# Rewritten set-up of three stages, and another split of PSUM banks in attention

## The diff under test

- Mamba: forward weights are issued by SyncE, backward weights and constants by ScalarE's queue, with a semaphore each; each direction's set-up waits for its own.
- Attention, first image: the rows are loaded, normed, turned, projected and stacked by halves; constants go through ScalarE's queue, the 72 stacking DMAs of both halves are shared by SyncE (queries) and ScalarE (keys); the rotary sums have two buffers in turn; V's products and the first maxima are put between the 96 first tiles, which wait for the first half alone.
- Attention, all images: the RMS norm's mean square is worked out on 25 numbers a row from the layer norm's, without the second square and reduction over 1600 elements. `MI` has two banks in turn; `ST` has two banks and not three.
- Experts: the weights come in three groups with a semaphore each, and are scaled in five pieces; the 24 remainder loads move from ScalarE's queue to SyncE's.

```diff
-    RING = 3
-    def ring(par, i, n):
-        return (par * n + i) % RING
+    MX_RING, ST_RING = 3, 2
+    def ring(par, i, n, size):
+        return (par * n + i) % size
...
-        ST = [ctx.enter_context(nc.psum_tensor(f"at_ST{k}", [P, 512], F32)) for k in range(RING)]
+        ST = [ctx.enter_context(nc.psum_tensor(f"at_ST{k}", [P, 512], F32)) for k in range(ST_RING)]
-        MI = ctx.enter_context(nc.psum_tensor("at_MI", [P, 512], F32))
+        MI = [ctx.enter_context(nc.psum_tensor(f"at_MI{k}", [P, 512], F32)) for k in range(2)]
...
                 def open_task(t, where):
-                    if where != "pro" or t.r > 0:
-                        pe.wait_ge(mi_r, t.read(0))
+                    pe.wait_ge(mi_r, t.free())
...
-                    k, d = ring(par, i, 2 * NSI), back(par, i, 2 * NSI)
+                    k, d = ring(par, i, 2 * NSI, ST_RING), back(par, i, 2 * NSI, ST_RING)
                     pe.wait_ge(e_r, 2 * g + hh - d + 1 + 4)
...
-                pe.wait_ge(stacked[0], 72 * 16)
-                for j, n in LEAD_TILES:
+                pe.wait_ge(consts_in, 64)
+                pe.wait_ge(half_stacked[0], PER // 2)
+                for at, (j, n) in enumerate(LEAD_TILES):
                     tile(0, 0, j, n)
-                turn_max(Task("pro", 0, "MT0"), "pro", 0, 0, 0)
+                    if FIRST_V <= at < FIRST_V + NB:
+                        value(at - FIRST_V)
+                    if at == FIRST_MT:
+                        turn_max(Task("pro", 0, 0, "MT0"), "pro", 0, 0, 0)
+                pe.wait_ge(half_stacked[1], PER // 2)
...
+                def stack_keys(half):
+                    for a in (0, 3, 5, 1, 4):
+                        stack_part(act, 0, half, a, "k", half_stacked[half])
+                    act.wait_ge(p_rest2, (4, NG)[half])
+                    stack_part(act, 0, half, 2, "k", half_stacked[half])
...
-                pe.wait_ge(w_loaded, wl)
                 for k in range(2):
+                    pe.wait_ge(w_loaded[k], (F_IN, B_IN)[k])
...
-        NL_SP, NL_ACT = 16 * 11, 16 * 28
+        FIRST, MAIN, RESTS = 16 * 6, 16 * 9, 16 * 24
...
-                dve.wait_ge(loaded, NL_SP + NL_ACT)
-                dve.tensor_scalar(wf[:], wf[:], ln2[:], None, ALU.mult).then_inc(scaled, 1)
+                dve.wait_ge(first_in, FIRST)
+                def scale_weights(a, z):
+                    dve.tensor_scalar(wf[:, a:z], wf[:, a:z], ln2[:], None, ALU.mult).then_inc(scaled, 1)
+                scale_weights(WR, NW)
```

More of the change, by code:

```diff
@@ L529, in carries, with load_weights, load @@
             return b * (U - 2) * S + u * S + n + 1
-        wl = 0
+        F_IN, B_IN = 16 * 13, 16 * 16
+        def load_weights(queue, k, z):
+            def load(dst, name, rows=None):
+                src = d[f"L0_attn_{z}_{name}"]
+                queue.dma_start(dst, src if rows is None else src[rows]).then_inc(w_loaded[k], 16)
+            in_rows = d[f"L0_attn_{z}_in_w"].rearrange("(x p) c -> p x c", x=2)
+            queue.dma_start(raw_in[k], in_rows).then_inc(w_loaded[k], 16)
+            load(raw_conv[k][:], "conv_w")
+            for r in range(3):
+                load(raw_bc[k][32 * r:32 * r + 32, :], "xproj_w", slice(4, 36))
+            load(raw_dtx[k][:], "xproj_w", slice(0, 4))
+            load(raw_dtw[k][:], "dt_w")
+            load(raw_out[k], "out_w")
+            load(a_log[k][:], "A_log")
+            for t, n in ((conv_b, "conv_b"), (dt_b, "dt_b"), (skip, "D")):
+                queue.dma_start(t[k][:], d[f"L0_attn_{z}_{n}"].rearrange("(p a) -> p a", a=1)).then_inc(w_loaded[k], 16)
         with nc.Block() as block:
@@ L607, in _ @@
                 load_g(0)
[L608 to L624, removed]
+                sp.dma_start(ident[:], d["ident"]).then_inc(w_loaded[0], 16)
+                load_weights(sp, 0, "f")
                 load_g(1)
@@ L1152, in prep_tasks @@
     def prep_tasks():
-        return [(f"T{i}", 1) for i in range(NTR)] + [x for g in range(NG) for x in ((f"Q{g}", 1), (f"R{g}", 1))] + [("V0", 1), ("V1", 1)]
+        out = []
+        for half, groups in ((0, range(4)), (1, range(4, NG))):
+            out += [(f"{'TU'[half]}{i}", 1) for i in range(NTR)]
+            out += [x for g in groups for x in ((f"Q{g}", 1), (f"R{g}", 1))]
+        return out + [("V0", 1), ("V1", 1)]
     def image_tasks(last):
@@ L1191, in attn_phase, with __init__, free @@
     class Task:
-        def __init__(self, where, b, name):
+        def __init__(self, where, b, par, name):
             if where == "pro":
-                (w, self.r), bw, self.b = PRO[name], 0, 0
-            else:
-                (w, self.r), bw, self.b = (END if where == "end" else IMG)[name], b * IMG_W + PRO_W, b * IMG_R + PRO_R
-            self.made, self.j = bw + (w + 1), int(name[-1])
+                (self.w, self.r, self.before), bw, self.b = PRO[name], 0, 0
+                self.bank = self.w % 2
+            else:
+                (self.w, self.r, self.before), bw, self.b = (END if where == "end" else IMG)[name], b * IMG_W + PRO_W, b * IMG_R + PRO_R
+                self.bank = (par * IMG_W + PRO_W + self.w) % 2
+            self.made, self.j = bw + (self.w + 1), int(name[-1])
         def read(self, n=1):
             return self.b + (self.r + n)
+        def free(self):
+            return self.b + self.before
     h2r = d["h2"].rearrange("b t c -> (b t) c")
@@ L1274, in attn_phase, with mi, stack_part @@
         y_r = sem("y_r")
-        nl = 0
+        WEIGHTS = 17 * 16
+        PER = 72 * 16
+        TA = [t1, E[0][0:QROWS, 0, :]]
+        TB = [t2, E[0][0:QROWS, 1, :]]
+        QK = [qk, E[1][0:QROWS, 0, :]]
+        QR = [qr, E[1][0:QROWS, 1, :]]
+        NORMS = (4 + 8, 4 + 16)
+        def mi(t):
+            return MI[t.bank]
+        def stack_part(queue, par, half, a, rows, done):
+            n = (HALF if half == 0 else NB - HALF) * P
+            t0 = half * HALF * P
+            if rows == "q":
+                for h in range(NH):
+                    queue.dma_start(QS[par][D * a:D * a + D, h, t0:t0 + n],
+                                    parts[half][QPART[a]][D * h:D * h + D, 0:n]).then_inc(done, 16)
+            else:
+                for kv in range(NKV):
+                    r = (NH + kv) * D
+                    queue.dma_start(KS[par][D * a:D * a + D, kv, t0:t0 + n],
+                                    parts[half][KPART[a]][r:r + D, 0:n]).then_inc(done, 16)
         with nc.Block() as block:
@@ L1314, in stack @@
                     sp.wait_ge(r_pool, gb * (3 * NG) + 3 * ng + 3)
-                    n = (HALF if half == 0 else NB - HALF) * P
-                    t0 = half * HALF * P
                     for a in range(6):
[L1318 to L1324, removed]
+                        stack_part(sp, par, half, a, "q", stacked[par])
+                        stack_part(sp, par, half, a, "k", stacked[par])
                 def maxima(task, par, j):
-                    sp.wait_ge(mi_r, task.read(2))
+                    sp.wait_ge(mi_r, task.read())
                     sp.dma_start(QS[par][96:97, :, 512 * j:512 * j + W[j]], m1[:, 0:W[j]]).then_inc(m_in, 16)
@@ L1351, in image @@
                             if e == MTS[j] + 1 and (j < NJ - 1 or not last):
-                                maxima(Task(where, b, f"MT{(j + 1) % NJ}"), par if j < NJ - 1 else 1 - par, (j + 1) % NJ)
+                                maxima(Task(where, b, par, f"MT{(j + 1) % NJ}"), par if j < NJ - 1 else 1 - par, (j + 1) % NJ)
                     store(where, b, par, NJ - 1)
[L1355 to L1358, removed]
+                for half, ng in ((0, 4), (1, NG)):
+                    sp.wait_ge(p_part0, ng)
+                    for a in range(3):
+                        stack_part(sp, 0, half, a, "q", half_stacked[half])
+                    sp.wait_ge(p_part1, ng)
+                    for a in range(3, 5):
+                        stack_part(sp, 0, half, a, "q", half_stacked[half])
+                    sp.wait_ge(p_rest2, ng)
+                    stack_part(sp, 0, half, 5, "q", half_stacked[half])
+                maxima(Task("pro", 0, 0, "MT0"), 0, 0)
+                sp.wait_ge(first_sums, 4)
                 with sp.Fori(0, B // 2 - 1) as i:
@@ new lines, in _, with open_first, turn_half @@
+                    pe.transpose(MI[0][:, 384 + 32 * half:416 + 32 * half], raw[0:32, 2, half, :], ident[0:32, 0:32])
+                pe.transpose(MI[0][:, 448:512], raw_o[:], ident[0:C, 0:C]).then_inc(su_pe, 1)
+                def open_task(t, where):
+                    pe.wait_ge(mi_r, t.free())
+                def open_first(t):
+                    if t.w >= 2:
+                        pe.wait_ge(mi_r, t.free())
+                def turn_half(half, i):
+                    t = Task("pro", 0, 0, f"{'TU'[half]}{i}")
+                    open_first(t)
+                    if i == 0:
+                        pe.wait_ge(first_norms, NORMS[half])
```

(141 more changed lines are left out.)

331 lines of the change are left out of this document (195 added, 136 removed).

## The computation

```python
h = _L0_tok_ref(x, ...)
h = jnp.concatenate([broadcast(cls_tok), h], axis=1)
h = h + _L0_attn_ref(_layernorm(h), ...)          # Mamba, forward and backward weights
h = h + _L0_ffn_ref(_layernorm(h), ...)           # the two stages below
...
h = _rmsnorm(x, ln1_w)                            # attention, 4 heads of 16, 2 key heads
q, k, v = h @ wq.T, h @ wk.T, h @ wv.T
q = q * cos + _rotate_half(q) * sin
k = k * cos + _rotate_half(k) * sin
scores = where(causal, q @ k.T / sqrt(16), -1e30)
x = x + (softmax(scores) @ v) @ wo.T
flat = _rmsnorm(x, ln2_w)                         # top 2 of 8 experts
out = sum_e weights[:, e] * ((silu(flat @ w1[e].T) * (flat @ w3[e].T)) @ w2[e].T)
```

## Baseline

| what | value |
|---|---|
| median time (three runs) | 7212.65 us (7212.13 to 7215.85) |
| profiled execution, its time | 7215.6 us |
| profiled execution, its span | 7213.7 us |
| busy share: PE, DVE, ACT, POOL | 89%, 78%, 56%, 43% |
| mean granted TensorE clock | 0.946 |
| Mamba stage: first own instruction, first input projection | 501.1 us, 529.2 us |
| attention stage: first DMA issue, first tile, first step | 3363.9 us, 3491.3 us, 3546.0 us |
| experts stage: first DMA issue, first use of the weights | 6083.7 us, 6103.3 us |
| 3700 to 5600 us: busy PE, DVE, ACT of 1900 us | 1731, 1507, 1125 us |
| 3500 to 3520 us: busy PE, DVE; granted clock | 19.3, 19.9 us; 0.50 |

### Profiler output for the unedited kernel

One profiled execution on the slowest core, in us unless ns is written; L12 is line 12 of the kernel. 1 busy time (PEld: TensorE's weight loads), 2 busy tenths in 40 slices (PEclk: granted clock), 3 DMA queues, 4 the chain that ended last, 5 costly groups with the idle time before them and its releaser, 6 DMA issues. The chain is left out here.

```text
span 7213.7 us, 112723 instructions
## 1 busy us (share of the span) xinstructions
PE 6401.4 (89%) x32797; PEld 2879.1 (40%) x32797; DVE 5645.5 (78%) x8273; ACT 4058.4 (56%) x6184; POOL 3119.0 (43%) x2209
## 2 busy tenths in 40 slices
PE   7878888888888888885799989898999997999999
PEld 3334444444444444443233333343333333333333
DVE  3338999999999999996678787878878784666766
ACT  4446666666666666662256656565656665445544
POOL 2118888888888888885211120202111100111111
PEclk9989999999999999997699999999999998999999
DMA  7515665556555655554110101101010100000000
GB/s 111 82 37 198 204 200 198 202 192 205 196 200 198 202 193 200 197 197 116 26 24 9 24 10 23 19 19 25 9 24 9 24 4 16 18 18 18 18 20 14
DMA packets 383772, 667.33 MB, mean 93 GB/s; under 512 B 251874, under 2 KB 261802, under 8 KB 382986
## 3 DMA queue, kind: packets, MB, share of 16 engines
q1 hardware_dynamic: 377162, 647.10, 29.7%
q0 software_dynamic: 3840, 12.85, 1.1%
q10 hardware_dynamic: 2176, 0.34, 0.0%
HBM read 591.41 MB, written 38.85 MB: 87 GB/s over the span
## 5 line engine op out<-in xcount | busy, mean ns | idle before, releaser
L1583 ACT ACTIVATE at_E<-at_ST 128x512 f32<-128x512 f32 (+3 forms) x2944 | 1412.6, 550 | 1008.7 <-PE at_ST L1443 703.7
L1690 DVE TENSOR_REDUCE at_pm<-at_MX 128x1 f32<-128x512 f32 (+3 forms) x2912 | 1681.0, 623 | 370.8 <-PE at_MX L1419 245.3
L1028 POOL TENSOR_TENSOR mb_hc<-mb_hs,mb_cs 128x785 f32<-128x785 f32 x1024 | 1746.1, 1716 | 373.0 <-DVE mb_hs L963 339.6
L732 PE MATMUL mb_PY<-mb_hc,mb_ident 128*128 128x512 f32 (+1 forms) x4096 | 1525.2, 508 | 0.0
L1419 PE MATMUL at_MX<-at_KS,at_QS 96*128 96x512 bf16 (+3 forms) x2912 | 1063.2, 372 | 93.2 <-DVE at_pm L1690 62.7
L963 DVE TENSOR_TENSOR_SCAN mb_hs<-mb_dA,mb_carry,mb_PB 128x785 f32<-128x785 f32 x576 | 1065.3, 1849 | 90.7 <-DVE mb_PB L947 30.8
L1443 PE MATMUL at_ST<-at_QS,at_KS 98*128 98x512 bf16 (+3 forms) x3488 | 946.1, 331 | 88.6 <-DMA at_QS<-at_m 73.5
L732 PEld LDWEIGHTS mb_PY<-mb_hc,mb_ident 128*128 128x128 f32 x4096 | 760.8, 197 | 629.1 <-issue 520.9
L947 DVE TENSOR_TENSOR mb_PB<-mb_du,mb_PB 128x785 f32<-128x785 f32 x768 | 737.6, 960 | 80.6 <-PE mb_PB L719 68.8
L1462 PE MATMUL at_PO<-at_E,at_V 128*32 128x512 f32 (+3 forms) x6976 | 720.9, 500 | 11.9 <-ACT at_O L1590 11.7
L864 ACT ACTIVATE mb_dA<-mb_dt,mb_a_neg 128x785 f32<-128x785 f32 x768 | 696.3, 939 | 6.0 <-issue 3.0
(11 more groups left out here) (252 smaller groups left out, 8275.6 us busy)
## 6 DMA issues: line engine op xcount, KB each, us to landing
mb_cs<-scratch_bc_rows SPq DMA_DIRECT2D x512, 785.0 KB, 4.4
mb_bs<-scratch_bc_rows SPq DMA_DIRECT2D x256, 392.5 KB, 4.3
tok_img<-in_x_dram SPq DMA_DIRECT2D x16, 784.0 KB, 13.8
at_QS<-at_parts SPq DMA_DIRECT2D x192, 52.0 KB, 2.2
at_QS<-at_parts SPq DMA_DIRECT2D x192, 48.0 KB, 2.1
at_X<-scratch_h SPq DMA_DIRECT2D x8, 800.0 KB, 6.1
mo_x<-scratch_x SPq DMA_DIRECT2D x50, 128.0 KB, 2.4
mo_h<-scratch_h SPq DMA_DIRECT2D x50, 128.0 KB, 2.5
```

What stands on the lines that cost most here:

```text
L732: mm = pe.matmul(PY[:, lo:hi], ident[:], hc[n % KB][:, lo:hi], start=False, stop=n == S - 1, skip_group_check=True)
L1028: pool.tensor_tensor(hc[n % KB][:], hs[n % KB][:], cs[:, n % KB, :], ALU.mult).then_inc(hc_r, 1)
L1583: act.activation(E[(SOFF[j] + e) % 4][:, hh, a:z], ST[ring(par, 2 * (SOFF[j] + e) + hh, 2 * NSI)][:, a:z], ACT.Exp, scale=SC).then_inc(e_r, 1)
L1690: dve.tensor_reduce(pm[:, i % 4, h, c:c + 1], MX[ring(par, TOFF[j] + n, NTI)][:, 0:w], AX.X, ALU.max).then_inc(mx_r, 1)
```

## Forecast, written ahead of the run

Bounds: in set-ups a chain of loads and small operations, in attention's steps TensorE, busy 1731 of 1900 us. Sum: 7212.65 - 79 + 222 - 60 - 45, about 7250 us, range 7130 to 7320 us.

## On the chip

Slower: a run takes 1.6% more time than it did.

The changed kernel takes 7334.51 us (median of four runs, 7327.88 to 7342.01), the one before 7212.39 us: a ratio of 1.0164, with a 95% interval from 1.0151 to 1.0177. It is 122 us slower.

A forecast was written before the change was run, and what follows sets the result against it.

The forecast's parts named there:

- The set-ups end earlier: Set-ups of Mamba, attention and experts: first operations come some 7, 60 and 12 us sooner, 79 us off in all.
- The ring: Attention's steps: two score banks for three delay each pair's fourth score 0.42 us; 480 pairs 202 us, with narrow ones 222.
- The 20 us for narrow steps: Attention's steps: perhaps 20 us lost in narrow pairs, added to 202 us for 480 full pairs.
- The waits for the maxima go: Attention's steps: TensorE, later, finds VectorE ready more often; most of 58.6 us of waits goes, 60 us in the sum.
- The second small-task bank: Attention: a second PSUM bank for the small tasks removes about 45 us of TensorE's waits.
- The strongest way to the other side: Attention's steps: stalls fall mostly into time already lost, cost 60 us; 7140 us. Faster by over 0.2%: chance 0.38.

## Afterwards

### Why the prediction was wrong

The direction was right; the measured 7334.5 us lies above the range (7130 to 7320 us), and the loss of 122 us is over three times the 37 us that were forecast. The main cause of the measured outcome is the ring of the transposed scores, cut from three PSUM banks to two. (A PSUM bank holds one matmul result of up to 128 x 512 numbers until its reader is done; attention uses eight in both kernels, and a ring is a set of them used in turn.) Put alone into the kernel before, it took 7395.3 us against 7217.8, that is +177.5 us. The second cause is one that the prediction did not have: the change makes one block of 15.9 us of GpSimd's norm instructions, and the output projection waits behind it for 9 us an image, after which TensorE runs at the lower clock for 5 us. Cutting that block in two took the changed kernel from 7334.5 to 7264.1 us.

The steps of attention took 2537.7 us before and 2728.2 us now. One edit at a time, in that stretch of the profiled executions: two score banks for three +182.5 us, the norm block in one piece +71.9 us, the second bank of the small tasks -40.1 us, and the rest, mainly the shorter norm arithmetic, -23.8 us, together +190.5 us. The last of the four is what remains when the other three are taken back; no run isolates it.

The forecast adds up to +38 us, and the profiled span grew by 117.2 us. Of the 79 us between them, 72 are the norm block, 20 are the ring (182.5 us where 162 were left after absorption), 5 the second bank in the steps and 6 the set-ups and the scatter of the stage ahead of them; the shorter arithmetic takes 24 off.

- **The set-ups end earlier, 79 us.** Held: Mamba 7.0 us, attention 57.7 us, experts 12.7 us, 77 us in all, against 7, 60 and 12. For Mamba the agreement is partly luck: its first input projection comes 5 us sooner, and the rest is within the scatter of that stage. The first tile came at 3428.2 us, where 3427 us was forecast. All stages ran on behind these points as said. 25 us of attention's part hang on the second small-task bank: without it the set-up takes 149.2 us and not 125.0 us.
- **The ring: a pair of full steps loses 0.42 us, 222 us before what is absorbed.** The mechanism held: the trace of the changed kernel has the third score of a pair idle until the first exponential is done. The term was mis-sized: the third score comes 0.42 us later and not 0.34, the fourth 0.48 us later and not 0.42, and the pair loses 0.48 us. The forecast after absorption was 162 us; alone the ring measured 177.5 us, 170 of them in the steps, and 182.5 us in the steps beside the other edits. The 20 us for narrow steps were an allowance that no run separates. The Trainium skill (TensorE: Matmul & The Clock Gate, Step-by-step: what each phase is for) says of TensorE: "The MATMULs themselves stay in program order". The trace agrees: in the changed kernel a tile matmul, which needs no score bank, starts at 4309.85 us, behind the score that idles until 4309.63 us.
- **The waits for the maxima go, 60 us.** Mis-sized: 61.9 us fell to 22.5 us, so 39 us; with the ring alone cut it fell to 31.7 us, so 30 us. The time that TensorE lost elsewhere let VectorE catch up for part of them only.
- **The second small-task bank, 45 us.** Held in the steps, where it measured 40 us; its part in the set-up was inside the other term.
- **What was left out.** The prediction took the new norm arithmetic as part of an earlier first tile and did not look at where GpSimd executes it for later images. This is the step that failed, a cost put at nothing: it measured 72 us. The rows were there: two powers over 25 numbers a row take 4.33 us each, the first block 7.6 us, and the division of the rows already followed it at once, with 0.65 us of TensorE idle ahead of the projection. Adding 8.3 us to that block moves the projection by about 8 us in each of seven images, 58 us. The rest is clock: in the 9 us of idle the granted clock fell from 1.00 to the lower level, and the next matmuls, up to the next V products, took 5.17 to 5.29 us at 0.50 to 0.52 in each image. With the block in two they took 3.08 to 3.18 us at 1.00, 15 us less in all. Some 24 us the other way, which go with the shorter arithmetic in the steps, were left out as well.

The strongest way to the other side, stalls that fall into time lost anyway, did not happen: TensorE was the limit in the full steps (2310 of 2536 us busy), so there was little time to fall into.

### What to carry to other kernels

Before a ring of PSUM banks gets shorter, write down for one period when each bank is asked for and when its reader is done; if the reader finished just in time with the old depth, one bank less costs the difference in every period, here 0.48 us in each pair of steps. A bank goes to the producer that asks for it most often on the path, here 368 scores an image, and not to the one with 41 small tasks: with the norm block in two, the third bank of the scores is worth 185 us, the second of the small tasks 65 us. Whether a bank could have come from the ring of the tiles, which kept three, was not tried. Joining two blocks of work on a side engine costs the main engine the added length if something urgent queues behind them, and here some 2 us more an image at the lower clock: cut such a block where the urgent one arrives.

### What the runs showed that was not expected

- Halving the width of GpSimd's power nearly halves its time (4.33 us for 25 numbers a row, 2.44 us for 13, 2.27 us for 12), so on so few columns it is not a fixed cost.
- In attention's set-up, with one bank for the small tasks, TensorE alternated with VectorE: a projection of 2.02 us, then 0.8 us idle, at granted clock 0.50 to the end. The second bank, worth 25 us there, did two things. It took away about 15 us of idle (19.6 us became 5.0 us), and the busy time of the same matmuls fell from 38.9 to 27.7 us: TensorE then worked from 3395 to 3418 us with 0.8 us of idle, and the granted clock, 0.50 up to 3407 us, was 1.00 for the last 12 projection matmuls, which took 5.71 us where six pairs of 2.02 us took 12 us with one bank.
- In the 57.2 us of the first tiles in the changed kernel TensorE is busy 55.7 us and VectorE 52.3 us, at granted clock 0.50. From the first tile to the first step it was 54.7 us before, with nothing between the tiles but 3.5 us of idle at the end for the first maxima. So 50 matmuls of V's products, put between the tiles, cost 2.5 us net.
